# Graph attention with residual and layer norm: who normalises and stores the end of the last group, and where the flag is read

### What is the reference?

```python
Wh = x @ W
e = leaky_relu((Wh @ a[:d])[:, None] + (Wh @ a[d:])[None, :], 0.2)
e = where((adj > 0) | eye(N), e, -9e15)
x = layernorm(x + softmax(e, axis=1) @ Wh, axis=-1)     # eps 1e-5, no scale or offset
```

### What does the change do?

The first part of the last group (p = 15) is normalised by VectorE, as (y - mean) * rstd, in place of ScalarE, so `shift` isn't computed for it. The stores of the two parts are issued by SyncE and ScalarE alone: SyncE issues all four quadrants of p = 15 and two of p = 16, ScalarE the other two of p = 16, and GpSimd none. The four engines load the flag into their registers during group 2 (SyncE after the load of slot 24, ScalarE after the eighth mask, VectorE after tile 40, TensorE after tile 0), and branch on it at the end as before.

```diff
@@ -263,8 +263,10 @@
         SLOTS = NG * NC
         MASKS = SLOTS * UNITS
         TILES = NG * RT
-        O_ALL = 16 * (Q * (NG - 1) + 2)
-        O_LAST = 16 * 2 * (Q - 1)
+        O_ALL = 16 * Q * (NG - 1)
+        O_LAST = 16 * Q * 2
+
+        LOOK = 2
 
 
 
@@ -303,11 +305,11 @@
             queue.dma_start(adj_sb[quadrant(b), 0, :, k * width:(k + 1) * width], adj_piece(0, b, k * width, width)
                             ).then_inc(adj_unit_in[k], 16)
 
-        def store_last(queue, p, b, stored):
+        def store_last(queue, p, b):
 
             columns = slice((p - NG + 1) * HALF, (p - NG + 2) * HALF)
             queue.dma_start(out_rows[NB - 1, H - 1, b, :, columns],
-                            o_sb[quadrant(b), :, :].rearrange("p k d -> p (k d)")[:, columns]).then_inc(stored, 16)
+                            o_sb[quadrant(b), :, :].rearrange("p k d -> p (k d)")[:, columns]).then_inc(o_last, 16)
 
         block = ctx.enter_context(nc.Block())
 
@@ -324,13 +326,16 @@
                     sp.wait_ge(mask_ready, (s - AR + 1) * UNITS)
                 for b in range(2):
                     load_adj(nc.sync, s, b)
-            for p in range(NG - 1, PARTS):
-                sp.wait_ge(o_ready, NG + 2 * (p - NG + 1))
-                for b in range(2):
-                    store_last(nc.sync, p, b, o_last)
-
-            sp.wait_ge(wide_ready, 1)
-            is_wide = sp.value_load(wide[0:1, 0:1], min_val=0, max_val=1)
+                if s == (LOOK + 1) * NC:
+                    sp.wait_ge(wide_ready, 1)
+                    is_wide = sp.value_load(wide[0:1, 0:1], min_val=0, max_val=1)
+            sp.wait_ge(o_ready, NG)
+            for b in range(Q):
+                store_last(nc.sync, NG - 1, b)
+            sp.wait_ge(o_ready, NG + 2)
+            for b in range(2):
+                store_last(nc.sync, NG, b)
+
             with sp.If(is_wide > 0):
                 sp.wait_ge(o_out, O_ALL)
                 sp.wait_ge(o_last, O_LAST)
@@ -406,9 +411,6 @@
                 if g + 2 < NG:
                     spread_rho(g + 2)
                 store(g)
-            for p in range(NG - 1, PARTS):
-                pool.wait_ge(o_ready, NG + 2 * (p - NG + 1))
-                store_last(nc.gpsimd, p, 3, o_out)
 
         @block.scalar
         def _(act):
@@ -499,7 +501,7 @@
                                      bias=eps_sb[:, :]).then_inc(std_ready, 1)
 
             def normalise(p, tiles):
-                act.wait_ge(rstd_ready, p + 1)
+                act.wait_ge(rstd_ready, min(p + 1, NG))
                 if p > 0:
                     act.wait_ge(o_out, 16 * Q * group_of(p))
                 for a in tiles:
@@ -523,20 +525,19 @@
                     std_of(g - 1)
                 elif g > 0 and c == 6:
                     normalise(g - 1, range(K))
+                elif g == LOOK and c == 7:
+                    act.wait_ge(wide_ready, 1)
+                    is_wide = act.value_load(wide[0:1, 0:1], min_val=0, max_val=1)
             take_last_sums(0)
             std_of(NG - 1)
-            normalise(NG - 1, tiles_of(NG - 1))
-            act.wait_ge(o_ready, NG)
-            store_last(nc.scalar, NG - 1, 2, o_last)
             take_last_sums(1)
 
             std_of(NG)
             normalise(NG, tiles_of(NG)[:1])
             act.wait_ge(o_ready, NG + 2)
-            store_last(nc.scalar, NG, 2, o_last)
-
-            act.wait_ge(wide_ready, 1)
-            is_wide = act.value_load(wide[0:1, 0:1], min_val=0, max_val=1)
+            for b in range(2, Q):
+                store_last(nc.scalar, NG, b)
+
             with act.If(is_wide > 0):
                 with act.Fori(0, RT) as r:
                     act.wait_ge(w_scores, r + 1)
@@ -752,6 +753,9 @@
                     invert_std(g - 1)
                 elif g > 0 and t == 35:
                     shifts(g - 1)
+                elif g == LOOK and t == 40:
+                    dve.wait_ge(wide_ready, 1)
+                    is_wide = dve.value_load(wide[0:1, 0:1], min_val=0, max_val=1)
             for p in range(NG - 1, PARTS):
                 clear_denominators(p)
                 invert_denominators(p)
@@ -759,9 +763,16 @@
                 row_stats(p)
                 row_variances(p)
                 invert_std(p)
-                shifts(p)
-            dve.wait_ge(rstd_ready, PARTS)
-            dve.wait_ge(o_out, 16 * Q * (NG - 1))
+                if p < NG:
+                    dve.wait_ge(inv_ready, p + 1)
+                    dve.wait_ge(o_out, 16 * Q * (NG - 1))
+                    for a in tiles_of(p):
+                        last = nc.vector.tensor_scalar(o_sb[:, a, :], y[:, a, :], mv[:, a, 0:1], rstd[:, a:a + 1],
+                                                       ALU.subtract, ALU.mult)
+                    last.then_inc(o_ready, 1)
+                else:
+                    shifts(p)
+            dve.wait_ge(rstd_ready, NG)
             for a in tiles_of(NG)[1:]:
                 nc.vector.tensor_scalar(o_sb[:, a, :], y[:, a, :], rstd[:, a:a + 1], shift[:, a:a + 1],
                                         ALU.mult, ALU.add).then_inc(o_ready, 1)
@@ -823,7 +834,6 @@
 
             W_OWN = 19
             t_row_tiles = t_row.rearrange("p (n b h r k) -> p n h k b r", **nodes)
-            is_wide = dve.value_load(wide[0:1, 0:1], min_val=0, max_val=1)
             with dve.If(is_wide > 0):
                 dve.wait_ge(o_out, O_ALL)
                 dve.wait_ge(o_last, O_LAST)
@@ -951,6 +961,9 @@
                                         ).then_inc(tneg_spread, 1)
                 elif n // RT > 0 and n % RT == 8:
                     turn_sums(n // RT - 1)
+                elif n == LOOK * RT:
+                    pe.wait_ge(wide_ready, 1)
+                    is_wide = pe.value_load(wide[0:1, 0:1], min_val=0, max_val=1)
 
             for n in range(TILES - LAST, TILES):
                 aggregate_half(n, 0)
@@ -960,8 +973,6 @@
                     turn_sums(NG - 1)
             turn_sums(NG)
 
-            pe.wait_ge(wide_ready, 1)
-            is_wide = pe.value_load(wide[0:1, 0:1], min_val=0, max_val=1)
             with pe.If(is_wide > 0):
                 with pe.Fori(0, NB * H) as c:
                     pe.wait_ge(w_tnext_ready, c + 1)
```

### What did one profiled run look like?

How to read it: one execution, slowest core, us unless ns; L and a number is a source line. 1 busy time by engine, 2 the same in 40 slices (tenths; PEclk the granted TensorE clock), 3 DMA queues, 4 the chain that set the end, 5 groups by cost and what they waited for, 6 DMA issues and landing times.

```text
span 954.6 us, 8412 instructions
## 1 busy us (share of the span) xinstructions
PE 927.9 (97%) x2516; PEld 454.0 (48%) x2516; DVE 911.5 (95%) x1625; ACT 510.2 (53%) x248; POOL 72.0 (8%) x113
## 2 busy tenths in 40 slices
PE   7789999999999999999999999999999999999994
PEld 7534444444444444444444444444444444444883
DVE  3899999999999999999999999999999999999992
ACT  2665475564737555473755546375554637555421
POOL 3620000000000000000000000000000000000000
PEclk9999999999999999999999999999999999999998
DMA  9999999999999999999999999999999999999600
GB/s 261 323 348 349 343 261 344 268 351 298 321 339 278 347 270 351 283 321 337 270 347 266 351 286 322 335 275 347 258 350 287 320 339 271 345 258 350 202 11 15
DMA packets 276485, 281.64 MB, mean 295 GB/s; under 512 B 10080, under 2 KB 272672, under 8 KB 276432
## 3 DMA queue, kind: packets, MB, share of 16 engines
q1 hardware_dynamic: 136640, 136.46, 50.0%
q10 hardware_dynamic: 136192, 135.55, 49.4%
q0 software_dynamic: 3600, 9.02, 2.8%
HBM read 276.76 MB, written 4.23 MB: 294 GB/s over the span
## 4 chain that ended last, share of the span: by engine, by line
PE 92%; DVE 3%; DMA 2%; issue 1%; SPq 1%; ACT 0%; ACTq 0%; POOLq 0%; POOL 0%; DVEq 0%
PE acc L907 85%; PE acc L916 3%; PE proj L916 3%; DMA adj_sb<-in_adj_dram 2%; DVE pt L665 2%; PE turned L933 1%; SPq L286 1%; DVE mask_t L638 0%; DVE whv L588 0%; ACTq L298 0%; PE proj L866 0%; DVE mask_t L644 0%; ACT o_sb L506 0%; SPq L303 0%; DVE rho L612 0%
## 5 line engine op out<-in xcount | busy, mean ns | idle before, releaser
L907 PE MATMUL acc<-pt,whv 128*128 128x512 f32 x1920 | 831.5, 594 | 5.4 <-DVE pt L665 5.4
L665 DVE SCALAR_TENSOR_TENSOR pt<-rho,q,mask_t 128x512 f32<-128x512 f32 x1024 | 709.8, 754 | 7.5 <-PE acc L907 6.5
L907 PEld LDWEIGHTS acc<-pt,whv 128*128 128x128 f32 x1920 | 362.6, 190 | 462.2 <-issue 363.5
L440 ACT ACTIVATE mask_sb<-adj_sb 128x4096 uint8<-128x4096 int32 x127 | 456.0, 3610 | 160.7 <-DVE mask_t L638 127.9
L638 DVE STREAM_TRANSPOSE mask_t<-mask_sb 128x512 uint32<-128x512 uint32 x256 | 183.0, 715 | 0.0
L498 ACT ACTIVATE std<-mv,eps_sb 128x4 f32<-128x4 f32 (+1 forms) x17 | 5.1, 297 | 188.5 <-DVE mv L700 188.5
L401 POOL DMA_DIRECT2D out_dram<-o_sb x60 | 29.7, 501 | 526.5 <-ACT o_sb L506 526.3
L506 ACT ACTIVATE o_sb<-y,shift,rstd 128x128 f32<-128x128 f32 x63 | 26.1, 483 | 21.4 <-DVE shift L710 21.4
L916 PE MATMUL proj<-pt,whv 128*128 128x256 f32 x128 | 37.1, 379 | 0.0
L916 PE MATMUL acc<-pt,whv 128*128 128x256 f32 x128 | 36.9, 379 | 0.0
L394 POOL DMA_DIRECT2D rho<-rho_dram x15 | 8.6, 573 | 272.7 <-DVE pt L665 267.7
(11 more groups left out here) (80 smaller groups left out, 122.8 us busy)
## 6 DMA issues: line engine op xcount, KB each, us to landing
adj_sb<-in_adj_dram ACTq DMA_DIRECT2D x256, 512.0 KB, 13.8
adj_sb<-in_adj_dram SPq DMA_DIRECT2D x256, 512.0 KB, 13.1
rho<-rho_dram POOLq DMA_DIRECT2D x15, 256.0 KB, 6.3
out_dram<-o_sb POOLq DMA_DIRECT2D x60, 64.0 KB, 5.3
x_sb<-in_x_dram SPq DMA_DIRECT2D x16, 128.0 KB, 11.1
x_sb<-in_x_dram ACTq DMA_DIRECT2D x8, 128.0 KB, 9.6
x_sb<-in_x_dram POOLq DMA_DIRECT2D x8, 128.0 KB, 8.6
a_row<-in_L_gnn_a_dram ACTq DMA_DIRECT2D x1, 128.0 KB, 4.7
```

The lines of the kernel that those rows point to most:

```text
L440: nc.scalar.activation(words, bits, ACT.Relu, scale=MASK_SCALE).then_inc(mask_ready, 1)
L665: nc.vector.scalar_tensor_tensor(out=pt[:, n % PR, :], in0=rho[:, g % 2, :], scalar=q[:, t:t + 1], in1=mask_bytes[w % MT][:, :, k], op0=AL ...
L907: nc.tensor.matmul(acc[g % 2][:, :], whv[:, t, 0:D], pt[:, n % PR, :], start=t == 0, stop=t == RT - 1).then_inc(pt_used, 1)
```

### How fast was the old version?

| | |
|---|---|
| median of 3 runs | 957.28 us (956.20 to 957.49) |
| the profiled execution's own time | 956.4 us |
| its span in the trace | 954.6 us |
| TensorE busy | 927.9 us (97% of the span) |
| VectorE busy | 911.5 us (95%) |
| ScalarE busy | 510.2 us (53%) |
| GpSimd busy | 72.0 us (8%) |
| mean granted TensorE clock | 0.994 of full |

### What was predicted before the run?

The prediction took the end's path through ScalarE, and TensorE without slack in group 2, as the bounds: 957.28 - 1.65 (chain) - 1.2 (flag load) + 0.8 (reads in group 2) = 955.2 us, range 953.7 to 956.9.

### Faster or slower?

New time over old: 0.9941, so faster.

The changed kernel took 950.64 us, the median of six runs between 950.11 and 951.23 us; six runs of the kernel before, timed with it, had a median of 956.88 us. The ratio is 0.9941, with a 95% interval of 0.9931 to 0.9951: faster by 0.5 to 0.7%. The profiled execution took 951.23 us, its span in the trace is 949.4 us, against 956.4 and 954.6 us before.

A forecast was written before the change was run, and what follows sets the result against it.

The forecast's parts named there:

- VectorE's normalising of the first part frees ScalarE: Last group's end: ScalarE's copy of the second part's sums starts at about 940.55 us, moving that chain up 1.65 us.
- the stores "do not get longer": Last stores: SyncE's two take 0.78 us, as long as ScalarE's two should, against GpSimd's one ending at 947.28; no term.
- the 7.3 us behind the last store: End of the kernel: the flag's load, branch and landing, up to the span's end at 954.6 us, no engine busy.
- taking the load out brings 1.2 us: End of the kernel: moving the flag's load away saves about 1.2 us, an estimate without a row of its own.
- TensorE's read in group 2 costs 0.8 us: Group 2: TensorE has no slack, so what its flag read stalls is lost, estimated at 0.8 us.
- The strongest way to a slower kernel: Group 2: reads drain TensorE and VectorE some 2 us each, giving about 959 us; slower by over 0.2% had chance 0.07.

### Why was the prediction wrong: GpSimd's drain was left out of the sum?

The measured outcome, 0.5 to 0.7% faster, has one main cause: GpSimd no longer works at the end of the last group. At the end of the program GpSimd has a drain of 6.9 to 7.6 us, whether four stores, one store or a mere wait came before it, and in the kernel before it came to that drain at 946.8 us, with its last store. The program therefore ended at 954.4 us, while SyncE and ScalarE had been done since 951.6. With the stores alone taken from GpSimd the kernel took 952.85 us, a ratio of 0.9957 to the kernel before, and the stretch from the last group's first root to the end fell by 3.7 us; with one 32 KB store given back to GpSimd in the changed kernel it grew by 3.3 us; and with GpSimd made to do no more than wait for the last values it grew by 2.7 us.

Step by step, as the forecast of 955.2 us put it:

- That VectorE's normalising of the first part frees ScalarE, and moves the second part's chain up by 1.65 us: right. The copy came at 940.41 against 942.20 us, the last values 1.79 us earlier, and with this alone the time fell to 954.73 us, a ratio of 0.9975.
- That the stores "do not get longer" and so bring nothing, SyncE's 0.78 us standing against GpSimd's one that ends at 947.28: this is the step that failed. It weighed the issue of the stores and not what each engine does behind its last one. Taking them from GpSimd was the largest term, 3.7 us on its own, and it had none in the sum.
- That the 7.3 us behind the last store are the flag's load, the branch and the landing, and that taking the load out brings 1.2 us: wrong on both counts. Those 7.3 us were GpSimd's drain, beside which the flag, the branch and the landing ran hidden. With the flag alone moved the ratio was 0.9996 (0.9986 to 1.0006): nothing. Only once GpSimd is out of the end is the flag worth anything: with the flag put back at the end of the changed kernel the end came 0.5 us later in the trace, and the median was 1.1 us higher, so that the 1.2 us of the sum may be near for that kernel. The rows of the kernel before give the load and its register work 0.9 us on ScalarE, from 946.9 us to the branch at 947.8.
- That TensorE's read in group 2 costs 0.8 us, since it has no slack: wrong, it costs nothing that shows. The timeline of the changed kernel shows one unbroken run of multiplications around the read, which the view of the flag's tile has at 154.6 us. And with the flag alone moved, the last group's first square root came at 940.06 us, against 940.13 before:

```profile
149.72 16.04 PE L917 MATMUL acc<-pt,whv 128*128 128x512 f32 x37
165.60 1.05 PE L943 MATMUL turned<-turn,ht 128*128 128x129 f32 x8
```

```profile
L966 PEldq TENSOR_LOAD <-wide x1: 490/490/490, 154.6 to 154.6; - x1
L331 SPq TENSOR_LOAD <-wide x1: 723/723/723, 169.8 to 169.8; - x1
L530 ACTq TENSOR_LOAD <-wide x1: 727/727/727, 187.5 to 187.5; - x1
L758 DVEq TENSOR_LOAD <-wide x1: 662/662/662, 189.5 to 189.5; - x1
```

- The strongest way to a slower kernel, reads that empty TensorE and VectorE of work for some 2 us each: it did not come. The reads took 0.49 and 0.66 us and left no gap in either engine's work.

The row that would have told was in the profile of the kernel before: the view of the program's last line gave GpSimd a drain of 7,620 ns from 946.8 us. A stretch of 7 us in which no engine is busy was priced by a list of things known to be in it, and not by asking which engine came to the end last. The direction came out as forecast, but most of the gain came from a step that the forecast had put at nothing.

### What carries over to other kernels?

Where a span ends in microseconds without busy time, look at the sequencers' own instructions there (drain, branch, semaphores), engine by engine, and find who arrives last; a gain that doesn't bring that engine's arrival forward is then worth nothing. Here GpSimd needed about 7 us between its last instruction and the end of the program, so its last work, even a mere wait, belongs that far ahead of the end, and the last stores belong on other queues. The flag cost nothing measurable when it was read in the middle of the kernel, where TensorE and VectorE ran on without a gap, while at the end it stood in the open as soon as GpSimd was out of the way.

### What did the runs show of the hardware?

GpSimd's drain at the end of the program took 7.54 to 7.62 us where stores came last, whether one or four, and 6.93 us behind a wait alone, against 7 to 87 ns on the other engines. At the program's start GpSimd's drain took 183 ns. What it does in these 7 us no run shows, nor whether a kernel whose GpSimd never issues a transfer has it too; that wasn't tried. The Trainium skill, page "VectorE: DVE Perf Modes", section "The DRAIN you can't avoid", gives about 12 ns on all five engines for the drains that the runtime puts ahead of and behind a program. Those here stand under lines of the kernel itself, so whether they are of that kind isn't shown: SyncE's 7 ns come near that figure, GpSimd's are far from it.

From a branch taken over code that isn't run to the engine's next instruction 2.7 to 4.0 us passed on TensorE, ScalarE and VectorE in the eight profiles. No run leaves the branch out, so that it is the branch which costs them is read from the rows and not tested. In the kernel before VectorE's drain came 3.3 us behind its branch (950.2 against 946.9). On TensorE the branch itself is 3.67 us long, and on ScalarE the branch takes 62 ns and the next instruction, its drain, comes 3.4 us later (951.2 against 947.8), though ScalarE doesn't wait for the stores' landing. The views of these lines for the kernel before:

```profile
L540 ACTq COMPARE_BRANCH  x1: 62/62/62, 947.8 to 947.8; - x1
```

```profile
L965 PEldq COMPARE_BRANCH  x1: 3666/3666/3666, 943.7 to 943.7; - x1
```

The Trainium skill, page "Runtime: NRT & Kernel Launch", section "Instruction fetch mechanics", says that a taken branch whose target isn't among the pages just fetched must wait for a transfer that brings the code. The trace agrees as far as it goes: after 946.9 us the two queues of kind instruction still moved 0.05 and 0.02 MB in the kernel before. With GpSimd out of the end the changed kernel ends on such a branch (ScalarE's at 946.1 us, its drain at 949.1) and, just as late, on SyncE's wait for the landing of the stores, which ended at 948.8 us.
